# A two-layer attention kernel: the order of the maxima's load and of GpSimd's work in layer 0, and the engine that divides the attention by its sums

## The diff under test

SyncE's list issues the load of the maxima at t = 7 ahead of the residual's load (s = 7) and of the store of y (s = 31), where it stood behind both. GpSimd's list has the totals, the inverse root and the products with it (normal) ahead of the step's first addition to zacc, where they stood behind it; the last two of these products of the second half share step 29, and ScalarE's last step over y (finish) follows one step behind each. The division of the attention by its sums leaves VectorE's list and stands in GpSimd's at t = 7, between the two additions to zacc.

```diff
+        NORMAL_AT = (21, 22, 23, 24), (27, 28, 29, 29)
...
+                    if t == NT - 1 and ahead(kind, u):
+                        load_maxima(it + 1, nxt)
                     if kind == "last" and s == 9:
...
                                 sp.wait_ge(fin_ok, mb * UNITS + g * CC + CC)
                                 store_y(mb, g)
-                    if t == NT - 1 and ahead(kind, u):
-                        load_maxima(it + 1, nxt)
...
-                            if s - VAR_AT[g] - 4 in range(CC):
-                                finish(mb, g, s - VAR_AT[g] - 4)
+                            for o in range(CC):
+                                if s == NORMAL_AT[g][o] + 1:
+                                    finish(mb, g, o)
...
-                    if t == NT - 1 and behind:
-                        divide(it - 1)
...
+                def divide(it):
+                    pool.wait_ge(zi_in, it * 128 + 128)
+                    pool.wait_ge(stage_ok, it + 1)
+                    pool.tensor_tensor(stage[:], stage[:], zi[:], ALU.mult).then_inc(mul_ok, 1)
...
                     if kind != "first":
+                        if s - 9 in range(UNITS) and (s - 9) % CC:
+                            total(mb, s - 9)
                         for g, o, at in ((0, 1, 15), (0, 2, 16), (0, 3, 17), (1, 1, 21), (1, 2, 22), (1, 3, 23)):
                             if s == at:
                                 square_sum(mb, g, o)
-                        if s - 1 in VAR_AT:
-                            root_of(mb, VAR_AT.index(s - 1))
-                    collect(kind, mb, s, 0)
-                    if kind != "first":
-                        if s - 9 in range(UNITS) and (s - 9) % CC:
-                            total(mb, s - 9)
                         for g in range(NH):
+                            if s == VAR_AT[g] + 1:
+                                root_of(mb, g)
                             if s == VAR_AT[g] + 2:
                                 root(mb, g)
-                            if s - VAR_AT[g] - 3 in range(CC):
-                                normal(mb, g, s - VAR_AT[g] - 3)
+                            for o in range(CC):
+                                if s == NORMAL_AT[g][o]:
+                                    normal(mb, g, o)
+                    collect(kind, mb, s, 0)
+                    if t == NT - 1 and not (kind == "first" and s < NT):
+                        divide(it - 1)
...
-                divide(B * PAIRS - 1)
                 for k in range(UNITS):
...
+                divide(B * PAIRS - 1)
                 for g in range(NH):
```

More of the change, by code:

```diff
@@ L1155, in maxima_low @@
                                       ALU.subtract).then_inc(nrow_ok, 1)
[L1157 to L1160, removed]
                 def center(mb, g, src):
```

## What the kernel has to compute

```python
xf = (x * cw[:, :, None, None]).reshape(B, C, N).transpose(0, 2, 1)     # x times a gate per channel
Q, K, V = heads_split(xf @ Wq.T + bq), ...                              # 8 heads of 64
scores = jnp.einsum('bhnd,bhmd->bhnm', Q, K) / d ** 0.5
w = jax.nn.softmax(scores + bias, axis=-1)
attn = jnp.einsum('bhnm,bhmd->bhnd', w, V)
attn = attn.transpose(0, 2, 1, 3).reshape(B, N, C) @ Wo.T + bo
y = _layernorm(xf + attn, gamma, beta)                                  # over the 512 channels
```

## The kernel as it stood

| what | before |
|---|---|
| time, median of 3 runs | 4000.13 us (3997.33 to 4007.99) |
| the profiled execution, its own time | 4011.05 us |
| its span in the profile | 4009.1 us |
| PE, DVE, ACT, POOL busy, of the span | 92%, 54%, 49%, 47% |
| granted TensorE clock, mean | 0.966 |
| POOL, one addition to zacc (L1298), 128x1024 | 2414 ns |
| POOL, one 128x512 product with scale (L1344), 560 to 2090 us | 1275 ns |
| DVE, one division stage<-stage,zi (L1160), 128x1024, 560 to 2090 us | 2026 ns, x21 |
| an issue of qb<-nrow_low to its landing, median | 1.8 us |

### One profiled run, no edit

One profiled execution on the slowest core, in us unless ns is written; L12 is line 12 of the kernel. 1 busy time (PEld: TensorE's weight loads), 2 busy tenths in 40 slices (PEclk: granted clock), 3 DMA queues, 4 the chain that ended last, 5 costly groups with the idle time before them and its releaser, 6 DMA issues. The chain is left out here.

```text
span 4009.1 us, 49352 instructions
## 1 busy us (share of the span) xinstructions
PE 3689.6 (92%) x14816; PEld 2151.1 (54%) x14816; DVE 2162.1 (54%) x2762; ACT 1951.3 (49%) x2831; POOL 1864.7 (47%) x1015
## 2 busy tenths in 40 slices
PE   4989999999999999998999865899999999999997
PEld 3546555556555465465555423455555555555554
DVE  4454453543634544443533522677777676868676
ACT  1234444444443453443444443556666575657564
POOL 0356686676676675674775862012122131303030
PEclk8999999999999999999999986999999999999998
DMA  6355435444454453454344213336363545546352
GB/s 205 95 143 150 149 107 145 150 135 128 131 164 119 136 159 115 125 153 134 113 152 137 54 34 124 89 85 202 93 190 111 166 126 151 159 126 198 99 159 79
DMA packets 249876, 530.39 MB, mean 132 GB/s; under 512 B 45008, under 2 KB 50768, under 8 KB 247536
## 3 DMA queue, kind: packets, MB, share of 16 engines
q1 hardware_dynamic: 249584, 526.81, 44.8%
HBM read 326.65 MB, written 115.34 MB: 110 GB/s over the span
## 5 line engine op out<-in xcount | busy, mean ns | idle before, releaser
L1298 POOL TENSOR_TENSOR zacc<-zacc,prob 128x1024 f32<-128x1024 f32 x448 | 1080.5, 2414 | 352.9 <-ACT prob L855 352.4
L855 ACT ACTIVATE prob<-ps_t 128x1024 f32<-128x1024 f32 x512 | 525.0, 1025 | 1110.4 <-PE ps_t L656 593.6
L1149 DVE TENSOR_REDUCE nmax<-ps_s 128x1 f32<-128x1024 f32 x512 | 626.4, 1223 | 769.9 <-PE ps_s L674 768.6
L1862 ACT ACTIVATE prob<-ps_s,nmax 128x1024 f32<-128x1024 f32 x512 | 569.5, 1113 | 509.5 <-DVE nmax L1991 506.5
L1991 DVE TENSOR_REDUCE nmax<-ps_s 128x1 f32<-128x1024 f32 x512 | 602.5, 1218 | 236.1 <-PE ps_s L1693 220.7
L655 PE MATMUL ps_t<-qa,ka 128*128 128x512 f32 x1024 | 462.2, 451 | 103.1 <-DMA qb<-nrow_low 61.0
L1705 PE MATMUL ps_o<-prob,vs 128*64 128x512 f32 x2048 | 499.6, 609 | 5.1 <-DVE vs L2002 4.4
L690 PE MATMUL ps_o<-prob,vt 128*64 128x512 f32 x2048 | 501.9, 611 | 1.1 <-ACT prob L855 1.1
L656 PE MATMUL ps_t<-qb,kb 70*128 70x512 f32 x1024 | 412.6, 403 | 0.0
L674 PE MATMUL ps_s<-ka,qa 128*128 128x512 f32 x1024 | 351.6, 425 | 34.7 <-DVE nmax L1149 17.6
L655 PEld LDWEIGHTS ps_t<-qa,ka 128*128 128x128 f32 x1024 | 196.6, 192 | 312.5 <-issue 208.5
(11 more groups left out here) (227 smaller groups left out, 5318.3 us busy)
## 6 DMA issues: line engine op xcount, KB each, us to landing
wm<-split_weights SPq DMA_DIRECT2D x114, 512.0 KB, 4.4
split_queries_keys<-sh SPq DMA_DIRECT2D x128, 256.0 KB, 2.0
split_queries_keys<-sl SPq DMA_DIRECT2D x128, 256.0 KB, 2.2
wqk<-split_qk_weights SPq DMA_DIRECT2D x60, 512.0 KB, 4.3
xraw<-in_x SPq DMA_DIRECT2D x8, 2048.0 KB, 7.8
qa<-split_queries_keys SPq DMA_DIRECT2D x32, 512.0 KB
ka<-split_queries_keys SPq DMA_DIRECT2D x32, 512.0 KB
qb<-split_queries_keys SPq DMA_DIRECT2D x32, 512.0 KB
```

Source lines behind the costliest of these rows:

```text
L855: act.activation(prob[SLOT[i]][:], ps_t[:], ACT.Exp).then_inc(exp_ok, 1)
L1149: dve.tensor_reduce(nmax[:, at:at + 1], ps_s[:], AX_X, ALU.max, negate=True).then_inc(max_ok, 1)
L1298: pool.tensor_tensor(zacc[j][:], zacc[j][:], prob[SLOT[2 * s + j]][:], ALU.add).then_inc(zacc_ok, 1)
L1862: act.activation(prob[SLOT[i + j]][:], ps_s[j][:], ACT.Exp, bias=nmax[:, n:n + 1], accum_out=zsum[:, n:n + 1]).then_inc(exp_ok, 1)
```

## Expected

The prediction took TensorE to bound layer 0. Maxima's load (about 50 us plus 12 of clock), totals (13) and root (up to 17) made about 90 us, taken as 75: 3925 us, range 3893 to 3965.

## Measured

Change in run time: -1.4%.

| what | before | after |
|---|---|---|
| time, median of 4 runs each | 4002.72 us | 3945.69 us (3944.7 to 3952.53) |
| ratio | | 0.9861, 95% interval 0.9843 to 0.9880 |
| span of the profiled execution | 4009.1 us | 3944.0 us |
| PE, DVE, ACT, POOL busy | 3689.6, 2162.1, 1951.3, 1864.7 us | 3674.5, 2094.4, 1949.0, 1925.9 us |
| granted TensorE clock, mean | 0.966 | 0.973 |

The change gains 57 us, 1.4%. GpSimd took over 61 us of work from VectorE, and TensorE's waits for GpSimd have not grown for it, but for one of 3.2 us that was 0.9.

What follows compares the result with a forecast made beforehand.

Steps and rivals of the forecast that it cites:

- TensorE bounds layer 0: Layer 0: TensorE is busy 271.33 of an image's 286.00 us, and only shortening its idle 15 us counts.
- The maxima's load, issued ahead of the store of y: At six image ends, maxima loaded first land before TensorE asks; with the residual's load place, about 50 us gained.
- slow clock: First products behind the long gap take 0.79 us against 0.45; an estimated 2 us a gap, 12 us more gained.
- the smaller stall behind the residual's load: At s = 7, maxima waits of about 2.5 us each; counted as 2.1 us an image in six images.
- The totals: The mean's 2.2 us wait an image for GpSimd's totals, behind a zacc addition, goes: 13 us gained.
- the root: ScalarE's root waits 3.0 us for the last product with scale; six TensorE waits for exponentials fit: up to 17 us.
- Some of it turns into the next wait: Of about 90 us of gains, some become the next wait behind, so 75 us is taken.
- The price on GpSimd: GpSimd gains 4 x 2.4 us an image over 193.88, under 80% of a shortened image, catching up at t = 0.
- The other side: Division waits for zi, zacc lags, exponentials and TensorE stall some 4 us in 28 pairs: about 4035 us; slower given 0.05.

## Afterwards

### Why the prediction was right in its time and wrong in its first cause

The prediction had 3925 us, a gain of 75, with a range of 3893 to 3965; the kernel took 3945.69 us, inside it, a gain of 57. Point by point:

**TensorE bounds layer 0, and only its idle time counts: right.** Between the profiled executions the span fell by 65.1 us and its busy time by 15.1, from 3689.6 to 3674.5 us; most of the gain is idle time.

**The maxima's load, issued ahead of the store of y, gives back 50 us of stall and 12 of slow clock, the largest term: wrong.** The stall did leave the maxima's place (44.0 us, then none, from 560 to 2090 us), and from there the prediction took it as gained. With the load moved alone the kernel took 4003.49 us against 3997.43, a ratio of 1.0019: the 44.0 us for maxima became 43.3 us for the next pair's operands, one step later. The slow clock did not go either: TensorE was busy 3688.2 us there and 3689.6 before. The prediction never asked what else stands behind the store of y. The operands do, they are needed at t = 1, and in the kernel before they came in time only because TensorE had just stood 6.25 us for the maxima. The term was also summed with 2.1 us for the smaller stall behind the residual's load, where its own rows leave 2.5; that is a slip of some 2 us. With GpSimd's order and the last pass changed already, the early load even cost: 3948.46 us with it and 3936.36 without, on one chip, with the division on VectorE in both. With the division on GpSimd in both the ratios are 0.9861 with it and 0.9851 without, which the runs do not tell apart. The load waits until the maxima are split, and holds back a store that could have gone out sooner.

**The main cause, which the prediction did not price: the store of y goes out earlier.** The last product with scale stands in step 29 instead of 30, so ScalarE's last pass over y ends in step 30, and the store no longer starts after the next image has asked for its data. With that one product back in step 30 and all else changed, the store waited for a pass that ended 3.6 us after the maxima's load was issued in full (941.98 against 938.38), TensorE waited some 7 us an image for operands again, and the kernel took 3973.41 us, ratio 0.9934 where the whole change has 0.9861. That is about half of the gain. The prediction does not name this move; the row that showed its worth was one it used, the store's start at 953.97 us, 4.8 us after the maxima were ready.

**The totals, 13 us, and the root, up to 17: right.** Both waits vanished in every kernel with GpSimd's new order. With the last product back in step 30 they are about the gain that stays, 26 us, the other half. For the totals the mechanism is the one that was argued: an addition that waits for the sums at t = 0 held the shorter work behind it.

**Some of it turns into the next wait: right, but too small.** The allowance was 15 us. In fact the waits for operands grew by 26 us over the span, from 17.1 to 43.3. A kernel that leaves out the store at the image's end in six images, and sends 1 MB of other data at step 20 instead, took 3928.62 us. Its waits for operands at an image's start were 0.9 to 1.7 us where the changed kernel has 2.4 to 2.7; those in step 9 stayed at about 2 us. So the store accounts for about half of the waits at an image's start and for little of the others.

**The price on GpSimd, 4 x 2.4 us an image, absorbed at t = 0: right that it costs nothing, and right in part on where it is absorbed.** A division took 2391 ns on GpSimd, and on VectorE 2026 ns on the mean, between 1.36 and 3.04 us. The GPSIMD Engine Reference of the Trainium skill (3.1, cycle accounting) gives 1.96 times VectorE's time for a two-input operation of 2048 columns. The trace agrees at 1024 columns where the two engines do little else: the last division of the layer took 1.23 us on VectorE before and 2.35 on GpSimd after, 1.91 times; in the steady stretch, with both in use, it is 1.18 times. Beside a kernel that differs only by the division on VectorE, from 560 to 2090 us, GpSimd's waits for the sums fell from 123.5 to 108.1 us and those for exponentials from 213.5 to 187.0, and in this stretch ScalarE waits for no addition. The division's place moved the time by nothing that was resolved: 0.9851 with it on GpSimd and 0.9859 without, where the maxima stay behind the store, and 0.9861 and 0.9900, with overlapping intervals, where they go ahead of it.

**The other side, a division that waits for zi and drags the exponentials: did not happen.** In the changed kernel only the last of the layer's 32 divisions has idle time before it, 6.4 us; ScalarE waits 10.2 us for that one, where it waited 9.0 for VectorE's.

So the time was right by luck, as two errors met: 62 us for a move that gains nothing by itself, and nothing for the store, whose earlier start gains some 28. With the 26 us of the totals and the root that is about the 57 us measured.

### What to carry to other kernels

Where several loads stand behind one store in a queue's list, removing the wait for the first of them can just show the wait for the second, as it did here (44.0 us, then 43.3). Before crediting such a move, list everything in the queue behind the item that is late, with the time at which each is needed; if more than one is late, the item itself has to go out earlier. Here the cure was upstream, one number in GpSimd's list that let ScalarE finish a step sooner.

### What the runs showed of the hardware

The end of an image is also the end of a loop's body, and there the queue of SyncE loses time that it does not lose elsewhere. At a pair's end inside the body the changed kernel issues the load of kb right behind the scores that it waits for (they end at 1082.17 us, it goes out at 1082.20). At an image's end those scores end at 937.77 us and the load goes out at 941.14, 4.2 us after the queue's last item, the store, was issued in full (936.92). It is 4.2 us as well with the maxima moved alone (955.84 to 960.07) and with the last pass back in step 31 (942.65 to 946.90). With the store's traffic at step 20 it is 2.7 us (930.62 to 933.34), and with GpSimd's order and the last pass alone, where the store goes out ahead of the maxima's load, 2.9 (934.25 to 937.12). In these two the scores end late, at 932.34 and 935.75, so that only the last 1.0 and 1.4 us have no other reason in the trace. So between 1.0 and 2.9 us go with the loop's end, and at least 1.3 more where the 1 MB store stands right ahead of it.

ScalarE loses time there too. Its table load at the top of the loop's body has 3.2 to 3.7 us of idle time before it in the changed kernel, and 1.5 to 1.8 with GpSimd's order and the last pass alone; the exponentials behind it are the wait of 0.8 to 1.6 us in step 0. In the three kernels where the store goes out only as ScalarE ends its last pass (the kernel before, the maxima moved alone, the last pass back in step 31) it has 0.9 to 1.3 us. That both engines fetch their next instructions by DMA behind the store would fit, as the profile lists instruction queues among its DMA; no run shows it.

From the issue of kb to the first search that uses the operands the changed kernel takes 15.1 us (941.14 to 956.28). It is 15.0 to 15.2 us with the maxima moved alone, with GpSimd's order and the last pass alone, with the last pass back and with the store's traffic at step 20, in all of which TensorE waits for the operands there. So the operands are late because their loads are issued late, and not because they take longer behind the store. The Trainium skill, in DMA: Bandwidth & Descriptors (Two DMAs through the same engine are not ordered), says that within one queue of one DMA engine descriptors start in order. No run here shows that order by itself, as wherever the store stands ahead of the loads they are issued behind it as well.
